# Moving the attention weights' loads and products forward in a conditioned sequence mixer and transformer block

## The chip, the cores and the metric

The kernel runs on the 8 cores of one Trainium2 chip. Every core works on 16 of the 128 sequences and holds its own copy of all weights; the cores exchange nothing. The metric is the device time in microseconds of the slowest core.

## The reference, cut to what matters

Each sequence has 64 tokens of 256 features and one condition vector of 256 numbers. Layer 0 makes a small mixing network for each sequence out of its condition. Layer 1 is a transformer block whose norms are scaled and shifted by the condition (FiLM).

```
h  = gelu(layernorm(cond) @ W1 + b1)              # the conditioner's first layer
a1, bb1, a2, bb2 = split(h @ W2 + b2, 4)          # W2: 256 x 8192, the 8 MB stream of weights
y  = gelu((x @ a1) @ bb1)                         # rank 8, for each sequence
x  = x + (y @ a2) @ bb2
n  = film(rmsnorm(x), cond, film1_w)
Q, K, V = n @ q_w + q_b, n @ k_w + k_b, n @ v_w + v_b
x  = x + softmax(Q @ K.T / 16) @ V @ proj_w + proj_b
n  = film(rmsnorm(x), cond, film2_w)
x  = x + gelu(n @ mlp_w1 + b) @ mlp_w2 + b
```

The attention weights are fused before use: `g = q_w @ k_w.T / 16` takes the place of Q and K, and `vp = v_w @ proj_w` that of V and the projection. The biases go through the same weights and become one vector for the scores, one for the values and one for the output. None of these products depends on x.

## The kernel before, in words

Each engine runs one list of instructions, written out by hand, in order; semaphores tie the lists together. No planner reorders anything. SP issues all loads on one queue (L372 to L393). In order: the first quarter of W2 (`w2c_in[0]`, 2 MB, four pieces of 512 KB, with the condition and the small vectors behind the first piece), x (1 MB, `x_in`), quarters 1 and 2 (2 MB each), the last quarter (three pairs of 512 KB and two ends of 256 KB), film1's weights `film_raw[0]` (512 KB), `qk_sb` (512 KB), `vp_in_sb` (512 KB), and then mlp_w1 (1 MB), film2's weights (512 KB) and mlp_w2 (1 MB).

TensorE (its block begins at L907, its list of calls at L1213) consumes the stream piece by piece in `factor` (L983, the products at L989) and `last_factor` (L994, at L1003), turns the factors round (`a_transpose`, `order_b`, `order_half`), and applies them: `to_rank` (L1019), `from_rank` (L1038) and `from_rank_half` (L1056). The two calls of `from_rank_half` give the second layer-0 product in two halves of the features; the second half completes x after layer 0 (`x1`). The call ahead of it in the list is `film_products(0)` (L1068, products at L1077), which waits for film1's weights. So the second half is queued behind film1's load.

Behind `from_rank_half(1)` the list of before has `film_transpose(0)`, `score_weights()` (g, L950), `mean_square(0, 0)` and `mean_square(0, 1)` (L1092, L1096), `bias_products()` (L973), `value_weights()` (vp, L950), `bias_transpose()` (L980), `film_products(1)`, and then `keys(0)` (L1106), `values(0)` and the rest of attention for four chunks of 256 tokens, and the MLP.

For chunk 0, the way from x to `keys(0)` goes through five engines' lists: VectorE adds the second half to x (`mixed(0, 1)`, L706), ScalarE squares it (L503), TensorE sums the squares over the features (`mean_square(0, 0)`, L1092), ScalarE makes the inverse root (L509, L512), VectorE multiplies and adds (`norm_film`, L720 and L723, after GpSimd's product `gain`, L437) and rounds the result (`high_h1`, L736). Between `norm_film(0, 0)` and `high_h1(0)` VectorE's list has `bias_evacuate` (L673).

`keep_busy(n)` (L1208) is n products of 128x128 ones into a bank that nobody reads: idle products.

## Time and profile before

| | us |
|---|---|
| median of 3 runs (lowest to highest) | 122.36 (122.05 to 123.81) |
| the profiled execution, its own time | 122.77 |
| its span on the slowest cores (6 and 7) | 121.0 |
| spans of all eight cores | 119.0 to 121.0 |
| TensorE busy in the span | 104.0 (86%) |
| VectorE / ScalarE / GpSimd busy | 65.9 / 56.4 / 12.9 |
| read from HBM | 13.99 MB, all between 1 and 49 us |

The span runs from the first to the last instruction of a core; the profiled execution took 1.77 us more than the span of its slowest core. All rows are of core 6 where nothing else is said. Each fp32 product is recorded as two matmuls, so x16 in a row of L989 is 8 instructions.

### The profile page before, as it was taken

Reading aid. Unit: us, or ns where it says so; the run is one execution under the profiler, and the core shown is the slowest. Engines: PE = TensorE matmul, PEld = TensorE weight load, DVE = VectorE, ACT = ScalarE, POOL = GpSimd, SP = SyncE. Lnnn points to the kernel's source line nnn. Section 1 sums busy time; section 2 is a strip of 40 time slices with the busy share of each in tenths; the row PEclk is TensorE's granted clock in tenths of the full one; section 3 lists DMA queues with packets and bytes.
Section 4 is the critical chain, followed back from the end, with each engine's and each line's share of the span. In section 5 each row is a group of like instructions: output and inputs, shape, how many; then the busy total and the mean of one; then the engine's idle time right before and its main releaser. Section 6 shows DMA issues by size and latency. Waiting matters only on the chain.

```text
span 121.0 us, 2055 instructions; the slowest of 8 cores (119.0 to 121.0 us)
## 1 busy us (share of the span) xinstructions
PE 104.0 (86%) x774; PEld 78.4 (65%) x774; DVE 65.9 (55%) x149; ACT 56.4 (47%) x122; POOL 12.9 (11%) x28
## 2 busy tenths in 40 slices
PE   0049968499889997999999799999999999999890
PEld 0047523144566755999987788788888888888580
DVE  0162011000114789999899999785398468302861
ACT  4052010014622498878887549787993055002400
POOL 7000000000003292000044000240000000000000
PEclk9999999955899999999999999999999999999999
DMA  2999999999999992000000000000000130000004
GB/s 60 291 264 303 316 356 299 340 320 356 322 326 324 324 336 104 5 3 0 5 0 0 0 0 0 5 0 0 0 0 0 50 129 3 0 0 0 0 0 173
DMA packets 4377, 15.17 MB, mean 125 GB/s; under 512 B 504, under 2 KB 776, under 8 KB 3984
## 3 DMA queue, kind: packets, MB, share of 16 engines
q1 hardware_dynamic: 4368, 15.04, 38.8%
q8 instruction: 6, 0.10, 0.3%
q14 instruction: 3, 0.02, 0.1%
HBM read 13.99 MB, written 1.05 MB: 124 GB/s over the span
## 4 chain that ended last, share of the span: by engine, by line
PE 66%; DMA 14%; DVE 9%; SPq 4%; ACT 2%; issue 2%; DVEq 0%
DMA stream<-cond_w 14%; PE ps_q L911 7%; PE ps_q L912 7%; PE ps_q L913 7%; PE ps_c L911 6%; PE ps_c L912 6%; PE ps_c L913 6%; PE ps_c L1106 4%; DVE stream L723 4%; PE ps_q L989 3%; SPq L375 3%; PE ps_c L1153 2%; DVE stream L720 2%; PE ps_q L1003 2%; PE ps_c L1044 2%
## 5 line engine op out<-in xcount | busy, mean ns | idle before, releaser
L554 ACT ACTIVATE x_sb<-ps_q,head_sb 128x512 f32<-128x512 f32 x16 | 11.0, 689 | 16.5 <-PE ps_q L913 16.5
L794 DVE TENSOR_TENSOR gelu_lo<-x_sb,gelu_hi 128x512 fp32r<-128x512 f32 x16 | 11.8, 739 | 3.7 <-ACT x_sb L554 2.9
L911 PE MATMUL ps_c<-gelu_hi,w_hi 128*128 128x512 f32 (+1 forms) x34 | 12.9, 380 | 0.7 <-DVE gelu_lo L794 0.7
L437 POOL TENSOR_TENSOR stream<-stream,film_sb 128x512 f32<-128x512 f32 x8 | 9.6, 1214 | 32.7 <-DVE stream L784 30.4
L911 PE MATMUL ps_q<-h_hi,w_hi 128*128 128x512 f32 x32 | 13.0, 405 | 0.0
L912 PE MATMUL ps_c<-gelu_hi,w_lo 128*128 128x512 f32 (+1 forms) x34 | 12.8, 377 | 0.0
L913 PE MATMUL ps_c<-gelu_lo,w_hi 128*128 128x512 f32 (+1 forms) x34 | 12.8, 377 | 0.0
L912 PE MATMUL ps_q<-h_hi,w_lo 128*128 128x512 f32 x32 | 12.5, 390 | 0.0
L913 PE MATMUL ps_q<-h_lo,w_hi 128*128 128x512 f32 x32 | 12.5, 390 | 0.0
L989 PE MATMUL ps_q<-stream,hid 128*32 128x256 f32 x96 | 9.6, 531 | 2.0 <-DMA stream<-cond_w 2.0
L677 DVE COPY a_sb<-ps_c 128x256 f32<-128x256 f32 x2 | 0.8, 424 | 17.9 <-PE ps_c L1016 17.9
L791 DVE CAST gelu_hi<-x_sb 128x512 fp32r<-128x512 f32 x8 | 3.4, 428 | 9.1 <-ACT x_sb L554 7.6
L911 PEld LDWEIGHTS ps_c<-gelu_hi,w_hi 128*128 128x128 f32 x34 | 6.4, 188 | 2.3 <-DVE gelu_lo L794 1.1
L723 DVE TENSOR_TENSOR stream<-stream,film_sb 128x512 f32<-128x512 f32 x8 | 7.7, 964 | 0.3
L989 PEld LDWEIGHTS ps_q<-stream,hid 128*32 128x32 f32 x96 | 3.1, 138 | 6.8 <-issue 3.5
L720 DVE TENSOR_TENSOR stream<-stream,rstd 128x512 f32<-128x512 f32 x8 | 6.0, 752 | 2.2 <-ACT rstd L512 2.2
L913 PEld LDWEIGHTS ps_c<-gelu_lo,w_hi 128*128 128x128 f32 x34 | 6.4, 188 | 1.2
L912 PEld LDWEIGHTS ps_c<-gelu_hi,w_lo 128*128 128x128 f32 x34 | 6.4, 188 | 1.2
L911 PEld LDWEIGHTS ps_q<-h_hi,w_hi 128*128 128x128 f32 x32 | 6.0, 188 | 1.3
L913 PEld LDWEIGHTS ps_q<-h_lo,w_hi 128*128 128x128 f32 x32 | 6.0, 188 | 1.3
L912 PEld LDWEIGHTS ps_q<-h_hi,w_lo 128*128 128x128 f32 x32 | 6.0, 188 | 1.1
L919 PE MATMUL ps_q<-ident,cond_n 16*128 16x16 f32 x2 | 0.4, 258 | 6.9 <-DVE cond_n L639 6.9
(156 smaller groups left out, 208.2 us busy)
## 6 DMA issues: line engine op xcount, KB each, us to landing
stream<-cond_w SPq DMA_DIRECT2D x15, 512.0 KB, 16.6
stream<-mlp_w SPq DMA_DIRECT2D x2, 1024.0 KB, 19.8
x_sb<-x_t SPq DMA_DIRECT2D x1, 1024.0 KB, 12.6
film_raw<-film SPq DMA_DIRECT2D x2, 512.0 KB, 19.1
out_t<-gz SPq DMA_DIRECT2D x3, 256.0 KB, 2.2
stream<-cond_w SPq DMA_DIRECT2D x2, 256.0 KB, 18.6
qk_sb<-qk_t SPq DMA_DIRECT2D x1, 512.0 KB, 18.7
vp_in_sb<-v_t_proj SPq DMA_DIRECT2D x1, 512.0 KB, 20.2
```

Source lines behind the costliest of these rows:

```text
L375: sp.dma_start(w2c_sb(m)[:, k, odd].rearrange("p g d -> p (g d)"), w2c_d[m, k, odd]).then_inc(w2c_in[m][k][odd], 16)
L437: pool.tensor_tensor(per_seq(to), per_seq(x1[c]), of_film(f, 0, c), ALU.mult).then_inc(gain_done[f], 1)
L554: act.activation(gelu_f[:, n % UR, :], u_slot[n % UR][:, :], ACT.Gelu, bias=cols["mlp_b1"][:, j:j + 1]).then_inc(gelu_done, 1)
L720: dve.tensor_tensor(h, h, rstd[n][c % 2][:, :].unsqueeze(1).broadcast_to([P, KT, C]), ALU.mult).then_inc(scaled[n], 1)
L723: dve.tensor_tensor(per_seq(h), per_seq(h), of_film(n, 1, c), ALU.add).then_inc(h_done[n], 1)
L791: dve.tensor_copy(gelu_hi[:, n % UR, :], gelu_f[:, n % UR, :]).then_inc(gelu_hi_done, 1)
L794: dve.tensor_tensor(gelu_lo[:, n % UR, :], gelu_f[:, n % UR, :], f32(gelu_hi[:, n % UR, :]), ALU.subtract).then_inc(gelu_lo_done, 1)
L911: pe.matmul(outp, w_hi, r_hi, start=start, stop=False)
L912: pe.matmul(outp, w_lo, r_hi, start=False, stop=False)
L913: return pe.matmul(outp, w_hi, r_lo, start=False, stop=stop)
L989: last = pe.matmul(factor_ps[m][32 * g:32 * g + 32, :], hid[:, k, odd, :], w2c_sb(m)[:, k, odd, g, :], start=False, stop=ends)
L1106: pe.matmul(half(ps_c[c], e), g[:, k, e * P:(e + 1) * P], hi[:, k, :], start=(k == 0 and g is g_hi), stop=False)
```

## The change: loads, products and idle products

Loads: `qk_sb` and `vp_in_sb` are issued directly behind x, ahead of quarter 1 of W2; their place behind film1's weights is empty. Products: `score_weights` and `value_weights` stand behind `factor_open(2)`, `bias_products` and `bias_transpose` between the pieces of quarter 1. The banks for g and vp become `ps_c[1]` and `ps_c[0]`, which `from_rank` writes later, so `from_rank` now waits until g and vp are split into their high and low parts. ScalarE's and VectorE's parts of this work move in their lists likewise. Idle products: seven at the start of TensorE's list, seven behind the transposes of the condition, seven behind the first `a_transpose`, and one ahead of the third piece of quarter 2.

```diff
--- before.py
+++ after.py
@@ -206,7 +206,7 @@
         def half(ps, n):
             return ps[:, n * C:(n + 1) * C]
 
-        g_ps, vp_ps = ps_q[2], ps_q[3]
+        g_ps, vp_ps = ps_c[1], ps_c[0]
         bias_rows_ps = ps_q[0][0:3 * P // 4, 0:D]
         bias_ps = ps_q[0][:, D:D + KT * 3 * P // 4].rearrange("p (k b) -> p k b", k=KT)
         const_ps = ps_q[0][:, NV:NV + 1]
@@ -380,13 +380,13 @@
                             sp.dma_start(b2_sb[:, :, :], b2_d).then_inc(b2_in, 16)
                 if m == 0:
                     sp.dma_start(x_t[:, :, :, :], x_d).then_inc(x_in, 16)
+                    sp.dma_start(qk_sb[:, :, :, :], qk_d).then_inc(qk_in, 16)
+                    sp.dma_start(vp_in_sb[:, :, :, :], vp_d).then_inc(vp_in, 16)
             for n in range(3):
                 sp.dma_start(last_rows(n // KT, n % KT), w2c_pairs_d[n]).then_inc(pairs_in[n], 16)
             for odd in range(2):
                 sp.dma_start(last_rows(KT - 1, KT - 1, odd), w2c_ends_d[odd]).then_inc(ends_in[odd], 16)
             sp.dma_start(film_raw[0][:, :, :], film_d[0]).then_inc(film_in[0], 16)
-            sp.dma_start(qk_sb[:, :, :, :], qk_d).then_inc(qk_in, 16)
-            sp.dma_start(vp_in_sb[:, :, :, :], vp_d).then_inc(vp_in, 16)
             sp.wait_ge(factor_mm, 1)
             sp.dma_start(w1_raw, w1_d).then_inc(w1_in, 16)
             sp.dma_start(film_raw[1][:, :, :], film_d[1]).then_inc(film_in[1], 16)
@@ -555,6 +555,8 @@
                                bias=cols["mlp_b1"][:, j:j + 1]).then_inc(gelu_done, 1)
 
             factor_evacuate(0)
+            g_evacuate()
+            vp_evacuate()
             factor_evacuate(1)
             ordered_evacuate()
             for c in range(NCH):
@@ -567,13 +569,11 @@
             ordered_half(1)
             square(0, 0)
             square(0, 1)
-            g_evacuate()
             inv_rms(0, 0)
             square(0, 2)
             square(0, 3)
             high(0, 0)
             high(0, 1)
-            vp_evacuate()
             high(0, 2)
             inv_rms(0, 1)
             high(0, 3)
@@ -819,6 +819,10 @@
 
             a_evacuate(0)
             own_rows(0)
+            g_low()
+            vp_low()
+            bias_evacuate()
+            bias_vectors()
             a_evacuate(1)
             own_rows(1)
             for c in range(NCH):
@@ -830,13 +834,9 @@
             mixed(2, 1)
             mixed(3, 1)
             square_sum(0, 1)
-            g_low()
             norm_film(0, 0)
-            bias_evacuate()
             high_h1(0)
             low_h1(0)
-            bias_vectors()
-            vp_low()
             film_evacuate(1)
             square_sum(0, 2)
             norm_film(0, 1)
@@ -906,6 +906,11 @@
 
         @block.tensor
         def _(pe):
+            def keep_busy(n):
+
+                for _ in range(n):
+                    pe.matmul(ps_q[0][:, 0:P], ones_f[:, :], ones_f[:, :], start=True, stop=True)
+
             def three(outp, w_hi, w_lo, r_hi, r_lo, start=True, stop=True):
 
                 pe.matmul(outp, w_hi, r_hi, start=start, stop=False)
@@ -913,11 +918,15 @@
                 return pe.matmul(outp, w_hi, r_lo, start=False, stop=stop)
 
 
+            pe.wait_ge(memset_done, 7)
+            keep_busy(7)
             pe.wait_ge(ident_made, 1)
             pe.wait_ge(cond_step, 3)
             for k in range(KT):
                 last = pe.transpose(cond_ps[:, k * B:(k + 1) * B], cond_n[:, k * P:(k + 1) * P], ident[0:B, 0:B])
             last.then_inc(cond_turned, 1)
+
+            keep_busy(7)
 
             def factor_open(m):
 
@@ -954,13 +963,11 @@
             def score_weights():
 
                 pe.wait_ge(qk_in, 16)
-                pe.wait_ge(factor_out, 3)
                 fused_product(g_ps, wq_t, wk_t, g_mm)
 
             def value_weights():
 
                 pe.wait_ge(vp_in, 16)
-                pe.wait_ge(b_done, 3)
                 fused_product(vp_ps, wv_t, wp, vp_mm)
 
             def bias_products():
@@ -1039,6 +1046,8 @@
 
                 pe.wait_ge(b_done, 1)
                 pe.wait_ge(y_done, 1)
+                pe.wait_ge(g_lo_done, 1)
+                pe.wait_ge(vp_lo_done, 1)
                 for d in range(KT):
                     for c in range(NCH):
                         last = pe.matmul(half(ps_c[c], d), b_sb[0][rows_of(c), d * P:(d + 1) * P], y_sb[0][rows_of(c), :],
@@ -1118,8 +1127,6 @@
                 if c == 0:
                     pe.wait_ge(fused_step, 4)
                     pe.wait_ge(film_done[0], 1)
-                if c == 1:
-                    pe.wait_ge(g_lo_done, 1)
                 hi, lo = in_pair(h_hi, c), in_pair(h_lo, c)
                 for j in range(TT):
                     if c >= 2:
@@ -1205,11 +1212,6 @@
                                      gelu_lo[:, n % UR, rows], start=(n == tiles[0]), stop=(n == tiles[1]))
                     last.then_inc(tail_mm, 1)
 
-            def keep_busy(n):
-
-                for _ in range(n):
-                    pe.matmul(ps_q[0][:, 0:P], ones_f[:, :], ones_f[:, :], start=True, stop=True)
-
             factor_open(0)
             factor_open(1)
             pe.wait_ge(hid_done, 2 * KT)
@@ -1221,21 +1223,29 @@
             for k in range(KT):
                 for odd in range(2):
                     factor(0, k, odd)
+            pe.wait_ge(const_done, 1)
             a_transpose(0)
+            keep_busy(7)
             to_rank(0)
             factor_open(2)
-            for k in range(KT):
-                for odd in range(2):
-                    factor(1, k, odd)
+            score_weights()
+            value_weights()
+            factor(1, 0, 0)
+            bias_products()
+            factor(1, 0, 1)
+            bias_transpose()
+            factor(1, 1, 0)
+            factor(1, 1, 1)
             order_b()
             factor(2, 0, 0)
             from_rank()
             factor(2, 0, 1)
+            pe.wait_ge(fused_step, 4)
+            keep_busy(1)
             factor(2, 1, 0)
             factor_open(3)
             factor(2, 1, 1)
             a_transpose(1)
-            pe.wait_ge(const_done, 1)
             keep_busy(2)
             last_factor(0, 0)
             to_rank(1)
@@ -1250,12 +1260,8 @@
             film_products(0)
             from_rank_half(1)
             film_transpose(0)
-            score_weights()
             mean_square(0, 0)
             mean_square(0, 1)
-            bias_products()
-            value_weights()
-            bias_transpose()
             film_products(1)
             keys(0)
             values(0)
```

SP's queue, where the two loads move. `stream<-cond_w` is W2, `qk_sb` and `vp_in_sb` are the attention weights, `film_raw` is film1's weights first and film2's later:

```order
 L382 DMA x_sb<-x_t 128x2048
+L383 DMA qk_sb<-qk_t 128x1024
+L384 DMA vp_in_sb<-v_t_proj 128x1024
 L375 DMA stream<-cond_w 128x1024 x8
-L384 DMA stream<-cond_w 128x1024 x3
-L386 DMA stream<-cond_w 128x512 x2
-L387 DMA film_raw<-film 128x1024
-L388 DMA qk_sb<-qk_t 128x1024
-L389 DMA vp_in_sb<-v_t_proj 128x1024
+L386 DMA stream<-cond_w 128x1024 x3
+L388 DMA stream<-cond_w 128x512 x2
+L389 DMA film_raw<-film 128x1024
```

Both loads now stand ahead of thirteen pieces of W2 and of film1's weights; the total up to and with film1 and the two loads is the same.

TensorE between the end of the stream and the first `keys`, before (L1064 is `from_rank_half(1)`, L950 the two fused products, L1092 and L1096 the mean squares, L973 and L980 the biases, L1077 the FiLM products):

```order
L1077 MATMUL ps_q<-film_raw,head_sb 32x128 x8
L1064 MATMUL ps_c<-y_sb,b_sb 128x256 x4
L1083 MATMUL ps_q<-ident,film_rows 128x128
L950 MATMUL ps_q<-qk_sb 128x256 x4
L1092 MATMUL ps_c<-sq_0,ones_f 128x256 x2
L1096 MATMUL ps_c<-row_1,ones_f 128x256
L973 MATMUL ps_q<-qk_sb,bias_cols 32x256 x2
L973 MATMUL ps_q<-vp_in_sb,bias_cols 32x256
...
L950 MATMUL ps_q<-vp_in_sb 128x256 x4
L980 MATMUL ps_q<-ident,bias_rows 128x96 x2
L1077 MATMUL ps_c<-film_raw,head_sb 32x128 x8
L1106 MATMUL ps_c<-h_hi,g_hi 128x256
```

And in the changed kernel, where the same functions stand nine lines further down (`from_rank_half(1)` is L1073):

```order
L1086 MATMUL ps_q<-film_raw,head_sb 32x128 x8
L1073 MATMUL ps_c<-y_sb,b_sb 128x256 x4
L1092 MATMUL ps_q<-ident,film_rows 128x128
L1101 MATMUL ps_c<-sq_0,ones_f 128x256 x2
L1105 MATMUL ps_c<-row_1,ones_f 128x256
L1086 MATMUL ps_c<-film_raw,head_sb 32x128 x8
L1115 MATMUL ps_c<-h_hi,g_hi 128x256
L1115 MATMUL ps_c<-h_hi,g_lo 128x256
```

L950's eight products, L973's six and L980's two are gone from this place; between the mean squares and the first `keys` only the FiLM products of film2 are left.

VectorE on the way from x to `keys(0)`, as a difference (L720 and L723 are `norm_film(0, 0)`, L736 and L745 the two parts that `keys(0)` reads):

```order
 L714 TENSOR_TENSOR row_1<-sq_1 128x256
-L727 SCALAR_TENSOR_TENSOR g_lo<-ps_q,g_hi 128x512
 L720 TENSOR_TENSOR stream<-stream,rstd_0 128x512
 L723 TENSOR_TENSOR stream<-stream,film_sb 128x512
-L673 COPY bias_rows<-ps_q 96x256
 L736 CAST h_hi<-stream 128x2x256
 L745 TENSOR_TENSOR h_lo<-stream,h_hi 128x2x256
-L664 TENSOR_SCALAR t_bias<-ps_q 128x2
-L665 TENSOR_SCALAR vp_hi<-ps_q 128x2x2
-L666 TENSOR_TENSOR att_bias<-ps_q,head_sb 128x2
-L668 SCALAR_TENSOR_TENSOR vp_lo<-ps_q,vp_hi 128x2x2
-L732 TENSOR_TENSOR vp_lo<-ps_q,vp_hi 128x2x256
```

All of it went to a place ahead of the second `a_evacuate`, early in the stream.

## Rows read from the trace of the kernel before

**Rows 1.** The cores: span and mean granted TensorE clock of each.
```profile
core 1: 120.5 us, clock 1.000
...
core 4: 119.0 us, clock 1.000
...
core 6: 121.0 us, clock 0.972
core 7: 121.0 us, clock 0.986
```

**Rows 2.** The page, part 2: busy share of the DMA engines in 40 slices, tenths.
```profile
DMA  2999999999999992000000000000000130000004
```

**Rows 3.** The timeline of SP's queue: start, us, what was issued.
```profile
18.96 1.52 SPq L387 DMA_DIRECT2D film_raw<-film  x1
...
21.20 3.78 SPq L389 DMA_DIRECT2D vp_in_sb<-v_t_proj  x1
```

**Rows 4.** The DMA view, issues: size, and us from issue to landing.
```profile
film_raw<-film SPq DMA_DIRECT2D x1, 512.0 KB, 18.5
...
vp_in_sb<-v_t_proj SPq DMA_DIRECT2D x1, 512.0 KB, 20.2
```

**Rows 5.** The timeline of TensorE: start, us, form, count [idle before, releaser].
```profile
32.72 0.61 PE L1211 MATMUL ps_q<-ones_f 128*128 128x128 f32 x4
...
38.91 0.65 PE L1077 MATMUL ps_q<-film_raw,head_sb 128*32 128x128 f32 x16
39.49 0.71 PE L1064 MATMUL ps_c<-y_sb,b_sb 32*128 32x256 f32 x8
...
40.30 1.89 PE L950 MATMUL ps_q<-qk_sb 128*128 128x256 f32 x8
42.03 1.03 PE L1092 MATMUL ps_c<-sq,ones_f 128*128 128x256 f32 x4
...
43.58 0.41 PE L973 MATMUL ps_q<-qk_sb,bias_cols 128*32 128x256 f32 x2
...
47.50 0.64 PE L1077 MATMUL ps_c<-film_raw,head_sb 128*32 128x128 f32 x16
48.07 0.39 PE L1106 MATMUL ps_c<-h_hi,g_hi 128*128 128x256 f32 x1
```

**Rows 6.** The timeline of TensorE on core 1, the end of the stream.
```profile
38.52 0.65 PE L1077 MATMUL ps_q<-film_raw,head_sb 128*32 128x128 f32 x16 [0.99 <-DMA film_raw<-film]
39.10 0.71 PE L1064 MATMUL ps_c<-y_sb,b_sb 32*128 32x256 f32 x8
```

**Rows 7.** The same on core 4, whose clock never fell.
```profile
37.63 0.71 PE L1064 MATMUL ps_c<-y_sb,b_sb 32*128 32x256 f32 x8
```

**Rows 8.** The timelines of ScalarE and VectorE on the way to the first keys.
```profile
40.73 1.15 ACT L503 ACTIVATE sq<-stream 128x512 f32<-128x512 f32 x2 [1.43 <-DVE stream L706]
...
44.12 1.23 DVE L720 TENSOR_TENSOR stream<-stream,rstd 128x512 f32<-128x512 f32 x1 [0.57 <-ACT rstd L512]
...
46.72 0.41 DVE L673 COPY bias_rows<-ps_q 96x256 f32<-96x256 f32 x1
47.05 0.41 DVE L736 CAST h_hi<-stream 128x512 fp32r<-128x512 f32 x1
```

**Rows 9.** Windows: stretch, length, PE, PEld, DVE, ACT, POOL busy, PEclk, DMA, GB/s.
```profile
20.70:24.00 3.30, 1.28 (x16) 0.32 (x16) 0.00 (x0) 0.00 (x0) 0.00 (x0) 1.00 0.93 322
24.00:30.90 6.90, 6.46 (x44) 2.93 (x45) 0.00 (x0) 2.83 (x6) 0.00 (x0) 0.51 1.02 339
...
39.50:48.10 8.60, 7.98 (x66) 5.30 (x62) 7.45 (x14) 6.20 (x12) 4.67 (x4) 1.00 0.75 260
```

**Rows 10.** Windows on core 7, the same columns.
```profile
27.30:30.70 3.40, 1.92 (x20) 0.83 (x20) 0.00 (x0) 1.63 (x5) 0.00 (x0) 1.00 1.02 359
30.70:34.10 3.40, 3.37 (x34) 2.62 (x38) 0.42 (x1) 1.28 (x1) 0.00 (x0) 0.50 0.97 322
```

**Rows 11.** Windows on core 4, the same columns.
```profile
26.00:29.40 3.40, 2.19 (x28) 0.83 (x20) 0.00 (x0) 2.06 (x4) 0.00 (x0) 1.00 0.99 328
```

## The prediction

> **What bounds the kernel now.** I read the spans of the cores first. They differ by 2.0 us, and the two longest are of cores whose mean clock is below 1; core 4, at full clock, needs 119.0 us [rows 1]. Then the page's DMA row: all sixteen engines are busy from slice 2 to slice 15, so up to about 45 us bytes are what the loads wait for [rows 2]. Then TensorE's list at the end of the stream. `film_products(0)` waits for film1's weights, and `from_rank_half(1)` stands behind it. I call the start of `from_rank_half(1)` T0. It is 39.49 us on core 6 [rows 5], 39.10 on core 1 [rows 6] and 37.63 on core 4 [rows 7]. Span less T0 is 81.5, 81.4 and 81.4: whatever happens before T0, the rest of the program takes 81.4 to 81.5 us. So the change can be judged by two questions: what does it do to T0, and what to the time after it?
>
> On core 1, T0 is set by the loads: TensorE waits 0.99 us for film1's weights [rows 6]. On core 6 they landed at 18.96 + 18.5 = 37.46 [rows 3, 4], 1.45 us before TensorE came to them at 38.91 [rows 5]; core 6 was late because its clock had fallen to half from 24.0 to 30.9 [rows 9].
>
> **T0: the two loads ahead of the stream.** The queue is in order and backlogged [rows 2]. Before, film1's weights, qk and vp are its 512 KB neighbours behind W2. Afterwards qk and vp are ahead of W2's last three quarters, and film1's weights are last of the same set of bytes. So they land where vp landed before: 21.20 + 20.2 = 41.40 on core 6 [rows 3, 4], 3.94 us later than they did. Everything of W2 behind x is late by about as much, and nothing hides it: the pieces arrive at the pace of the queue, and TensorE already waits for the last of them on core 1. `film_products(0)` takes 39.49 - 38.91 = 0.58 us [rows 5], so T0 becomes 41.40 + 0.58 = 41.98, **+2.49 us**. Core 6 keeps its lateness as slack for this; a core that was bound by the loads pays the whole shift. The bounds: +1.45 if the 1.05 MB of the two loads take 2.9 us, the pace of 359 GB/s in core 7's window [rows 10] (37.46 + 2.9 + 0.58 = 40.94); +4.4 if the clock falls once more near the end of the stream and costs the 1.9 us by which core 6's T0 lay behind core 4's. I take 2.49, the row of the core that sets the end.
>
> The early part costs nothing by this reckoning. Two idle products took 0.61 us [rows 5], so each group of seven takes 2.1 us, or 4.3 at half clock. The first group runs before the condition is there. The second delays the conditioner's first layer, the third stands ahead of `to_rank(0)`, and the fused products, the biases and ScalarE's and VectorE's parts follow; all of it ends before or between the pieces of quarter 1, which now land some 3 us later. That wait and the later waits for pieces are the cover. Without it, at half clock, 8.6 us of idle products and 2 x 5.65 us of the moved ones would hold up quarter 1; T0 keeps what TensorE cannot catch up, which I leave to rival D.
>
> **After T0: what no longer stands in the way.** TensorE's removed work here is large: L950 from 40.30 to 42.03, and L973, L950 and L980 with a wait from 43.58 to 47.50, together 5.65 us [rows 5]. But `keys(0)` needs chunk 0's normed x, and that chain is what remains:
> - `mean_square(0, 0)` needs the square, the first of two in the row that starts at 40.73, so done at 40.73 + 1.15/2 = 41.31 [rows 8]. It started at 42.03, behind g's products [rows 5]. Gain 0.7.
> - The inverse root and `norm_film` (from 44.12 to 46.72) keep their lengths [rows 8]. `bias_evacuate` between 46.72 and 47.05 is gone. Gain 0.33.
> - The rounded x is there at 47.05 + 0.41 = 47.46 [rows 8], while `keys(0)` started at 48.07, behind the bias transposes and `film_products(1)` [rows 5]. These no longer stand late, so `keys(0)` follows the rounding. Gain 0.6.
>
> Sum **1.6 us**. The bounds are 0.9, if the first 0.7 is lost again in `norm_film`, which then lies further under GpSimd's products, and 5.65, if TensorE's work were the bound all through. I take 1.6, since each link has its row. g's and vp's low parts leave VectorE too, but `norm_film(0, 0)` waited 0.57 for the root [rows 8]; what they gave is in the chain above already. From `keys(0)` on, the lists are the same.
>
> T0 and these links together: 121.0 + 2.49 - 1.6 = 121.9 us of span, 123.7 with the 1.77 us that the profiled execution had beyond its span; that execution was 0.41 above the median, so 123.2 on the median's footing. I call this **case A**.
>
> **The clock behind T0.** The removed products did one thing more: they kept TensorE at work while the norm was made. Between 39.50 and 48.10 it was busy 7.98 us of 8.60, at full clock [rows 9]. Now the stretch from the end of `from_rank_half(1)` (0.64 behind T0, at 42.6) to `keys(0)` (48.07 + 2.49 - 1.6 = 49.0) is 6.4 us long and holds FiLM's transpose (0.1, between 40.20 and 40.30), L1092 with its neighbour L1096 (43.58 - 42.03 = 1.55) and L1077 (0.57), 2.2 us in all [rows 5]. Where the clock fell before: on core 6 after 3.30 us with 1.28 busy [rows 9], on core 7 after 3.40 us with 1.92 busy [rows 10]. Core 4 had 2.19 of 3.40 and kept it [rows 11]. The new stretch has 2.2 in 6.4, quieter and longer than any of these. So I expect the clock at 1.2 GHz when `keys(0)` starts, on most cores, on the slow ones too. It came back on core 7 after 3.4 us of nearly unbroken work at half speed [rows 10], on core 6 after 6.9 [rows 9]. `keys(0)`, `values(0)` and what follows are bound by TensorE, so half of that stretch is lost: 1.7 to 3.4 us, less what already ran out in the quiet part. I take 1.8, near core 7's row. That gives 123.2 + 1.8 = **125.0, case B, my forecast**, with 124.3 to 126.6 as its own range.
>
> The Trainium skill, page TensorE: Matmul & The Clock Gate, section A second HAM failure mode: psum-queue depth-cycling, tells of a kernel in which TensorE pauses briefly between groups of products, so that its clock goes to and fro and the work between pauses pays for each return. By that rule every core pays, and the time is B's 125.0; by core 4's row alone, a paused engine that kept its clock, it is A's 123.2. The trace agrees with the rule on cores 6 and 7 and differs on core 4.
>
> **The rivals.**
> - **A**, 123.2 (122.5 to 124.2): the shift and the return as above, but the clock holds. For it: core 4. Against it: the new stretch is the quietest of them. It needs all slow cores to keep their clock, since the slowest counts. Chance 0.31.
> - **C**, faster: TensorE's own work, not the norm's chain, is the bound between T0 and `keys(0)`, and all 5.65 us come off. For it: 7.98 busy of 8.60 [rows 9]. Then the span is 121.0 + 2.49 - 5.65 = 117.8, the time 119.2, faster by 2.6%. It decides when `keys(0)` could start 4.9 us earlier behind T0, which is what 119.9 needs. Against it: the chain of squares, root, norm and rounding, 6.7 us of rows from 40.73 to 47.46 [rows 8], of which only the 1 us above was spent waiting on moved work. Chance 0.06, with all mixed ways to gain something.
> - **D**, far slower: the clock falls near the end of the stream and again behind T0. The first fall costs the 1.9 us that it cost core 6, as the stream now has no slack behind the loads: 125.0 + 1.9 = 126.9. For it: cores 6 and 7 fell in the stream. Against it: the late loads leave TensorE waiting anyway, which swallows part of a slow stretch. Chance 0.10.
> - The change may not do what it says: if the two loads land behind their products' turn, the products hold up quarter 1. They land behind x, in order, some 3 us ahead of quarter 1, so the hold-up could be no more than the 5.65 us of products less those 3 us, and TensorE has the waits of later pieces to catch up. That ends within D's range. It is in D's chance.
>
> **The numbers.** B 0.53, A 0.31, D 0.10, C 0.06. Predicted: B's 125.0. 2% is 2.4 us, so faster means below 119.9 and slower above 124.8; that is about what a measurement of this kernel can tell from no change. Below 122.6 lies C and a small part of A, above 126.8 half of D and the far end of B; so 122.6 to 126.8 should hold eight times in ten. Faster: most of C, 0.04. Slower: three quarters of B and D, with a little from the rest, 0.53. The remaining 0.43 is A, a quarter of B and the edge of C.
>
> **What would show it.** Film1's weights landing at about 41 us on all cores, and TensorE waiting for them with a row "<-DMA film_raw", shows the shift; T0 near 39 would refute it. `keys(0)` some 7.0 us behind T0, where it was 8.58 [rows 5], shows the return; 4 us would be C. A window at 0.50 in the 5 us behind the start of `keys(0)`, with L1106's successors at twice their length, shows B; 1.00 on all cores shows A. The part behind `keys(0)` should keep its length on a core whose clock holds. The prediction is wrong if the chain between T0 and `keys(0)` is shorter by more than I count, or if quarter 1's new cover is not enough and T0 goes beyond 43.

## The result and the profile after

| | before | after |
|---|---|---|
| median of 5 runs each, us (lowest to highest) | 122.05 (121.95 to 123.81) | 127.61 (126.50 to 127.98) |
| ratio of the times, 95% interval | | 1.045 [1.040, 1.050] |
| profiled execution / its longest span, us | 122.77 / 121.0 | 127.57 / 125.8 |
| T0 on the core that sets the end, us | 39.49 | 42.95 |
| T0 to `keys(0)`, us | 8.58 | 7.63 |

The changed kernel is 4.5% slower, 0.8 us beyond the upper end of the range. Ratios here and below leave out executions in which a whole die ran slow, so a ratio need not be the quotient of two medians; the profiled execution of after counts as one of these, but its time (127.57 us) and longest span (125.8) lie among those of the other four (126.50 to 127.98, and 124.7 to 126.2). The profiled executions differ by 4.80 us, and the whole of it can be read off three points of one core's list. In after every step stands nine lines further down: `from_rank_half(1)` is L1073, `film_products` L1086, `keys` L1115.

The cores of after, span and mean granted TensorE clock (the answer to [rows 1]):

```profile
core 1: 122.2 us, clock 0.986
core 2: 125.8 us, clock 0.973
core 3: 121.4 us, clock 0.986
...
core 5: 125.8 us, clock 0.973
core 6: 125.6 us, clock 0.973
```

The page's rows of clock and DMA (40 slices, tenths; the answer to [rows 2]):

```profile
PEclk9999999999999998559999999999999999999999
DMA  3999899999999930000000000000000040000004
```

The loads fill slices 2 to 14 of 3.1 us, up to about 44 us, where before it was 45. The clock falls in slices 16 to 18, behind T0. The spans lie 4.4 us apart, where before they lay 2.0 apart. Three cores (2, 5 and 6) form a late group. The cause is early in TensorE's list. Its timeline on core 5 of after, one of that group (start, us, form, count; L912 is the idle products, L996 `factor`, L959 the fused products):

```profile
7.26 3.36 PE L912 MATMUL ps_q<-ones_f 128*128 128x128 f32 x14
...
15.01 3.64 PE L996 MATMUL ps_q<-stream,hid 128*32 128x256 f32 x32
...
19.44 1.73 PE L912 MATMUL ps_q<-ones_f 128*128 128x128 f32 x14
...
22.73 1.99 PE L959 MATMUL ps_c<-qk_sb 128*128 128x256 f32 x8
24.56 1.89 PE L959 MATMUL ps_c<-vp_in_sb 128*128 128x256 f32 x8
26.38 0.64 PE L996 MATMUL ps_q<-stream,hid 128*32 128x256 f32 x8
...
42.38 0.64 PE L1086 MATMUL ps_q<-film_raw,head_sb 128*32 128x128 f32 x16
42.95 0.71 PE L1073 MATMUL ps_c<-y_sb,b_sb 32*128 32x256 f32 x8
```

And on core 1 of after, one of the early ones, the same list:

```profile
6.75 2.24 PE L912 MATMUL ps_q<-ones_f 128*128 128x128 f32 x14
...
11.31 1.93 PE L996 MATMUL ps_q<-stream,hid 128*32 128x256 f32 x32
...
17.32 1.99 PE L959 MATMUL ps_c<-qk_sb 128*128 128x256 f32 x8
...
20.98 0.64 PE L996 MATMUL ps_q<-stream,hid 128*32 128x256 f32 x8
...
25.18 0.64 PE L996 MATMUL ps_q<-stream,hid 128*32 128x256 f32 x8 [1.01 <-DMA stream<-cond_w]
...
39.71 0.71 PE L1073 MATMUL ps_c<-y_sb,b_sb 32*128 32x256 f32 x8
```

On core 5 the idle group took 3.36 us where 14 records at full speed take 1.73, and quarter 0 took 3.64 instead of 1.93. So TensorE reached quarter 1 at 26.38, 5.4 us later than core 1. I call this point V, the first product of `factor(1, 0, 0)`. From V to T0 core 5 shows no wait for a load at all; core 1 does. Film1's weights were in SBUF at 21.75 + 18.8 = 40.55 on core 5, issue and landing by the timeline of SP and the DMA view, 1.8 us before TensorE asked for them:

```profile
21.75 1.86 SPq L389 DMA_DIRECT2D film_raw<-film  x1
...
film_raw<-film SPq DMA_DIRECT2D x1, 512.0 KB, 18.8
```

On core 1 they were there at 21.86 + 16.9 = 38.76, 0.95 before T0. So on the cores that set the end the late T0 is TensorE's, not the load's. Core 6 of before had reached V at 19.59:

```profile
12.71 3.64 PE L989 MATMUL ps_q<-stream,hid 128*32 128x256 f32 x32
...
19.59 1.07 PE L989 MATMUL ps_q<-stream,hid 128*32 128x256 f32 x16
```

Core 5 of after is 6.79 us later at this point: 3.65 are the products of g and vp (22.73 to 26.38), and 3.14 lie ahead of them, where the idle groups stand. From V to T0 core 6 of before took 19.90 us, with waits of 1.38 and 0.62 us for pieces and a stretch at half speed [rows 9]; core 5 of after took 16.57. That gave 3.33 back, and 3.46 stayed. Core 4 of after was late in another way (T0 42.54): it reached V at 22.03, waited 0.93 us for a piece of the last quarter and then ran at a granted clock of 0.53 from 35 to 38.

Behind T0, the windows of core 5 of after (stretch, length, PE, PEld, DVE, ACT, POOL busy, PEclk, DMA, GB/s; compare [rows 9]):

```profile
42.95:46.00 3.05, 2.10 (x17) 1.13 (x13) 2.53 (x8) 1.15 (x2) 0.97 (x1) 1.00 0.69 255
46.00:49.20 3.20, 1.28 (x19) 0.67 (x18) 2.46 (x3) 3.13 (x7) 3.20 (x4) 1.00 0.02 8
49.20:52.60 3.40, 2.02 (x9) 2.05 (x10) 3.30 (x7) 2.18 (x5) 0.95 (x1) 0.51 0.00 0
52.60:56.00 3.40, 3.40 (x18) 3.40 (x17) 1.88 (x4) 1.23 (x3) 0.00 (x0) 0.50 0.00 0
56.00:60.00 4.00, 4.00 (x43) 3.60 (x42) 2.58 (x8) 3.10 (x10) 0.00 (x0) 0.99 0.01 2
```

The clock falls to 1.2 GHz just before `keys(0)` and is back after 56 us. It fell behind T0 on all eight cores. What TensorE and VectorE did there on core 5 of after (the answer to [rows 5] and [rows 8]):

```profile
44.87 1.13 PE L1101 MATMUL ps_c<-sq,ones_f 128*128 128x256 f32 x4 [0.95 <-ACT sq L503]
46.41 0.70 PE L1105 MATMUL ps_c<-row,ones_f 128*128 128x256 f32 x2 [0.41 <-DVE row L714]
...
50.58 0.55 PE L1115 MATMUL ps_c<-h_hi,g_hi 128*128 128x256 f32 x1 [2.90 <-DVE h_hi L736]
...
47.06 0.74 DVE L720 TENSOR_TENSOR stream<-stream,rstd 128x512 f32<-128x512 f32 x1 [0.70 <-ACT rstd L512]
47.84 1.42 DVE L723 TENSOR_TENSOR stream<-stream,film_sb 128x512 f32<-128x512 f32 x1
49.29 1.15 DVE L736 CAST h_hi<-stream 128x512 fp32r<-128x512 f32 x1
...
45.03 5.12 POOL L437 TENSOR_TENSOR stream<-stream,film_sb 128x512 f32<-128x512 f32 x4 [2.33 <-DVE film_sb L699]
```

Between its few products TensorE now waits: 0.95, 0.41 and 2.90 us. The rounding (L736) takes 1.15 us where it took 0.41 [rows 8]: 0.86 us of it lies under GpSimd's four `gain` products, which run from 45.03 to 50.15. In before they ended at 46.24, ahead of the rounding.

The sum on the core that sets the end: T0 +3.46 (39.49 to 42.95), T0 to `keys(0)` -0.95, and the clock +2.29 (span less T0 is 82.85 against 81.51, a rise of 1.34 although 0.95 came off). The clock's part is thus a remainder; `keys(0)` to `keys(1)` alone took 6.55 us on this core, where it was 4.11. 3.46 - 0.95 + 2.29 = 4.80.

### The profile page after: what moved, and what is told of

Its sections match the earlier page's. It is cut to its first block, busy times and chain, and to the rows that moved or that the text cites. A ratio compares the mean times of both kernels' runs of the same rounds, so it can differ in the third digit from the quotient of the medians.

```text
span 125.8 us, 2142 instructions; the slowest of 8 cores (121.4 to 125.8 us)
## 1 busy us (share of the span) xinstructions
PE 111.7 (89%) x818; PEld 87.9 (70%) x818; DVE 66.7 (53%) x149; ACT 56.5 (45%) x122; POOL 13.3 (11%) x28
## 3 DMA queue, kind: packets, MB, share of 16 engines
q1 hardware_dynamic: 4368, 15.04, 36.1%
## 4 chain that ended last, share of the span: by engine, by line
PE 78%; DVE 11%; DMA 3%; ACT 3%; issue 2%; SPq 0%; DVEq 0%; ACTq 0%
PE ps_q L916 7%; PE ps_q L917 7%; PE ps_q L918 7%; PE ps_q L996 6%; PE ps_c L916 6%; PE ps_c L917 5%; PE ps_c L918 5%; PE ps_q L912 5%; PE ps_c L1115 4%; DVE stream L723 3%; DMA cond_sb<-cond_head 3%; PE ps_c L959 3%; PE ps_c L1160 2%; PE ps_q L939 2%; PE ps_c L1120 2%
## 5 line engine op out<-in xcount | busy, mean ns | idle before, releaser
L912 PE MATMUL ps_q<-ones_f 128*128 128x128 f32 x52 | 10.4, 364 | 3.0 <-POOL film_mul L427 3.0
L912 PEld LDWEIGHTS ps_q<-ones_f 128*128 128x128 f32 x52 | 9.2, 266 | 3.6 <-POOL film_mul L427 3.0
L996 PE MATMUL ps_q<-stream,hid 128*32 128x256 f32 x96 | 8.9, 470 | 0.0
L723 DVE TENSOR_TENSOR stream<-stream,film_sb 128x512 f32<-128x512 f32 x8 | 7.7, 964 | 0.3
L1115 PE MATMUL ps_c<-h_hi,g_hi 128*128 128x256 f32 x16 | 5.2, 341 | 2.9 <-DVE h_hi L736 2.9
```

The costliest lines, as they stand in the source:

```text
L723: dve.tensor_tensor(per_seq(h), per_seq(h), of_film(n, 1, c), ALU.add).then_inc(h_done[n], 1)
L912: pe.matmul(ps_q[0][:, 0:P], ones_f[:, :], ones_f[:, :], start=True, stop=True)
L996: last = pe.matmul(factor_ps[m][32 * g:32 * g + 32, :], hid[:, k, odd, :], w2c_sb(m)[:, k, odd, g, :], start=False, stop=ends)
L1115: pe.matmul(half(ps_c[c], e), g[:, k, e * P:(e + 1) * P], hi[:, k, :], start=(k == 0 and g is g_hi), stop=False)
```

## The experiments

Three theories on T0: L, the loads (film1 lands later); M, TensorE's own moved products; I, the early idle products. Two behind T0: Q, the clock falls because the stretch is quiet; P, GpSimd's products stretch the norm. Ratios are against runs of the kernel before on the same chip; the median of those was 122.4 us for the first four kernels, 122.1 for the next four and 123.6 for the last two.

### Early idle products out of the changed kernel

```diff
-            pe.wait_ge(memset_done, 7)
-            keep_busy(7)
...
-            keep_busy(7)
...
             a_transpose(0)
-            keep_busy(7)
             to_rank(0)
```

> The changed kernel without its three early groups of seven idle products; loads and products stay where the change put them. Theory I (the early idle products make the slow cores late: on cores 2, 5 and 6 the second group ran at half clock for 3.36 us ahead of the conditioner's first layer, and T0 was 42.6 to 42.9 although film1's weights had landed by 39.2 to 40.6): the first layer starts at about 7.9 us again, T0 of the slowest core falls to 40.5 to 41.5, and the time from 127.6 to about 126. Theory L (the loads set T0, as the prediction had it): T0 and the time stay within 0.5 us of the changed kernel's. Theory M (the moved products are the burden: without early idle products they run at half clock on more cores): T0 is 43 or later and the time 127 to 129.

Measured 127.27 us, 1.038 [1.029, 1.046]; T0 from 40.34 to 43.22. The time and the latest T0 fit L and M, and theory I falls: without the idle groups, cores 1, 3 and 4 come as late as cores 2, 5 and 6 of after, with film1's weights there at 39.5 to 40.5, 2.5 us and more ahead of T0, which speaks against L on them. Quarter 0 starts at 12.87 on core 1 of this kernel, earlier than core 5's 15.01, but the clock is still low when g's product comes (start, us, form, count):

```profile
12.87 3.64 PE L992 MATMUL ps_q<-stream,hid 128*32 128x256 f32 x32
...
18.23 1.94 PE L1032 MATMUL ps_c<-x_sb,a_sb 128*32 128x256 f32 x16 [0.52 <-DVE a_sb L677]
...
21.25 3.74 PE L955 MATMUL ps_c<-qk_sb 128*128 128x256 f32 x8
24.82 1.89 PE L955 MATMUL ps_c<-vp_in_sb 128*128 128x256 f32 x8
26.64 0.64 PE L992 MATMUL ps_q<-stream,hid 128*32 128x256 f32 x8
```

g's product took 3.74 us, nearly twice its 1.99. So the idle groups cost time where they run slowly and bring about as much where they end the slow stretch. V is 26.64 here and T0 43.22, 16.58 later.

### The quiet stretch filled

```diff
             film_transpose(0)
+            keep_busy(3)
             mean_square(0, 0)
+            keep_busy(1)
             mean_square(0, 1)
             film_products(1)
+            keep_busy(9)
             keys(0)
```

> The changed kernel with 13 more idle products between the end of the stream and the first keys (3 behind FiLM's transpose, 1 between the mean squares, 9 behind the second FiLM products, about 0.25 us each, in time in which TensorE waited 0.95, 0.41 and 2.90 us). Theory Q (the clock falls because that stretch is quiet, and keys and values pay): the clock stays at 1.00 on most cores between 46 and 56 us, keys(0) to keys(1) takes 4.1 us as before instead of 5.7 or more, and the time falls by 1.6 to 2.5 us to 125.0 to 126.0. If the fall has another cause than the quiet stretch: the same fall, and 127.6 or more.

Measured 125.84 us, 1.026 [1.019, 1.033]: 1.8 us less than after. Windows of core 7 of this kernel behind its T0, 42.27 (columns as above):

```profile
45.30:48.50 3.20, 3.01 (x35) 2.29 (x34) 2.46 (x3) 3.11 (x7) 3.20 (x4) 1.00 0.21 84
48.50:51.90 3.40, 2.70 (x22) 2.41 (x21) 3.30 (x7) 2.35 (x6) 0.98 (x1) 1.00 0.00 0
```

The clock stays at 2.4 GHz, `keys(0)` to `keys(1)` is 4.25 to 4.29 us (5.37 to 6.61 in after, 4.11 on most cores of before), and span less T0 is 80.53 on core 7 and at most 80.93 on six others. Core 1 needed 82.32, but TensorE's last product started 77.67 us behind T0 there and 77.68 on core 5, so the rest lies in the last stores. Q holds. The rule cited in the prediction, the Trainium skill, page TensorE: Matmul & The Clock Gate, section A second HAM failure mode: psum-queue depth-cycling, agrees with the trace here in that the fall came on all eight cores of after (mean clock 0.972 to 0.986); a clock that goes to and fro does not show in the clock row of after, which has one fall.

### The two loads alone, in the kernel before

```diff
                     sp.dma_start(x_t[:, :, :, :], x_d).then_inc(x_in, 16)
+                    sp.dma_start(qk_sb[:, :, :, :], qk_d).then_inc(qk_in, 16)
+                    sp.dma_start(vp_in_sb[:, :, :, :], vp_d).then_inc(vp_in, 16)
...
             sp.dma_start(film_raw[0][:, :, :], film_d[0]).then_inc(film_in[0], 16)
-            sp.dma_start(qk_sb[:, :, :, :], qk_d).then_inc(qk_in, 16)
-            sp.dma_start(vp_in_sb[:, :, :, :], vp_d).then_inc(vp_in, 16)
```

> The kernel before with only the two loads moved behind x; all products stay where they were. Theory L: film1's weights land 1.1 to 3.9 us later, T0 follows on every core to 39.3 to 41.2, and the time is 123.0 to 124.5 (before 122.05). Theory I: the loads cost at most what film1's weights lie behind TensorE, 0.5 us or less on the slowest core, 122.0 to 122.6.

Measured 125.54 us, 1.024 [1.017, 1.031]. All eight cores move: T0 from 40.74 to 42.30 (before 37.27 to 39.49), film1's weights from 39.2 to 40.5, and everything behind T0 as before (8.58, 4.1, 81.3 to 81.5). The loads by themselves cost about 3 us, more than half of what the whole change costs, and more than theory L allowed (123.0 to 124.5 us). T0 lies 1.1 to 2.2 us behind film1's landing, not 0.6, as TensorE reached film1's products after they could start. The pieces of quarter 1 come later too: TensorE waits for them on every core, up to 2.06 us for one, and runs most of them, and `from_rank` behind them, at half speed (on core 0 `from_rank` in part). Core 7, whose T0 is the latest:

```profile
29.92 2.09 PE L1044 MATMUL ps_c<-y_sb,b_sb 32*128 32x256 f32 x16
```

In after this step (L1053) takes 1.15 us on cores 1 and 5. On five cores the mean clock shows it, 0.945 to 0.959; on cores 1, 3 and 6 it reads 1.000, though L1044 takes 2.06 to 2.09 us there too. Why TensorE is at half speed on all eight cores here is not settled.

### The three early idle groups alone, in the kernel before

```diff
+            pe.wait_ge(memset_done, 7)
+            keep_busy(7)
...
+            keep_busy(7)
...
+            pe.wait_ge(const_done, 1)
             a_transpose(0)
+            keep_busy(7)
             to_rank(0)
...
             a_transpose(1)
-            pe.wait_ge(const_done, 1)
```

> The kernel before with only the three early groups of seven idle products (at the start, behind the condition's transposes, behind the first turn of the factor). Theory I: on the cores where the second group runs at half clock the first layer starts 2.4 us later and quarter 0 ends 2 us later, T0 of the slowest core is up to 1 us later or the same, since the stream's later pieces give time to catch up; 122 to 123. Rival (a clock that is up early pays): cores that ran quarter 0 at half clock run it at full, T0 is at film1's landing plus 0.6 on all cores, and the time is 120.5 to 121.5.

Measured 122.72 us, 1.006 [1.001, 1.011], T0 37.22 to 39.26. By themselves they cost 0.6%, by the interval 1.1% at most; the rival, that a clock which is up early pays (120.5 to 121.5), falls.

### Both edits of the first two experiments in the changed kernel

```diff
-            keep_busy(7)
...
             film_transpose(0)
+            keep_busy(3)
             mean_square(0, 0)
+            keep_busy(1)
             mean_square(0, 1)
             film_products(1)
+            keep_busy(9)
```

> The changed kernel without the early idle products and with the 13 idle products in the quiet stretch: the two edits of the first runs together. If the stretch's price and the lateness of T0 are separate terms that add up: T0 of the slowest core stays at 42 to 43.3, span less T0 is 80.6 to 80.9 as with the 13 products alone, and the time is 127.3 - 1.8 = 125.5. If the early idle products matter once the stretch behind is repaired, it differs from 125.8 by over 1 us.

Measured 126.06 us, 1.033 [1.026, 1.040]; T0 up to 43.38, span less T0 80.6 to 80.9, as with the stretch filled alone. The two parts stay separate, but only 1.2 us came off, not the expected 1.8: without the early idle groups span less T0 had been 82.0 to 82.1 on the slowest cores (1, 3 and 4), not 82.85.

### The gains held back, the stretch filled

GpSimd's products for chunks 1 to 3 wait until chunk 0 is rounded; the last group of idle products is 5 instead of 9.

```diff
+                if f == 0 and c in (1, 2):
+                    pool.wait_ge(h1_hi_done, 1)
+                if f == 0 and c == 3:
+                    pool.wait_ge(h1_lo_done, 2)
                 to = (h1, h2)[f][c]
```

> The changed kernel with idle products in the quiet stretch (3, 1 and 5), and GpSimd's products for chunks 1 and 2 held until chunk 0's rounding is done, for chunk 3 until chunk 1's low part is done. Theory P (the return was 0.94 us and not 1.6 because chunk 0's rounding ran beside GpSimd's product and took 1.15 us where it takes 0.41 alone; the norm's two steps are stretched too): VectorE's multiply, add and rounding fall from 0.74, 1.41 and 1.15 to about 0.68, 0.69 and 0.41, keys(0) starts 6.1 to 6.4 us behind T0 where it was 7.64, and the time is 125.84 - 1.4 = 124.2 to 124.8. Rival (the rounding is long for another reason, or the held products are late for the next chunks): 7.6 us behind T0, or a later keys(1), and 125.5 to 126.5.

Measured 124.76 us, 1.022 [1.014, 1.030]. VectorE on core 1 of this kernel:

```profile
46.59 0.69 DVE L724 TENSOR_TENSOR stream<-stream,rstd 128x512 f32<-128x512 f32 x1 [0.71 <-ACT rstd L516]
47.32 0.69 DVE L727 TENSOR_TENSOR stream<-stream,film_sb 128x512 f32<-128x512 f32 x1
48.04 0.43 DVE L740 CAST h_hi<-stream 128x512 fp32r<-128x512 f32 x1
...
49.31 1.07 DVE L718 TENSOR_TENSOR row<-sq 128x256 f32<-128x256 f32 x1
50.30 1.53 DVE L724 TENSOR_TENSOR stream<-stream,rstd 128x512 f32<-128x512 f32 x1
```

P holds: the same three rows take 1.81 us instead of 3.31, and T0 to `keys(0)` is 6.14 us on seven cores (7.06 on core 3). The end of this execution is set by core 1, which reached V at 21.56 and ran the pieces behind it partly at half speed (T0 42.48). A little returns as a debt: chunk 1's rows lie beside the held products now, and `keys(0)` to `keys(1)` takes 4.55 instead of 4.26. The Trainium skill, page SBUF — State Buffer, section SBUF: two separate sides, says that VectorE and GpSimd share a pair of ports that one instruction locks for its whole length, and counts a VectorE instruction with two SBUF inputs among those that need it. L727 at 0.69 us alone and 1.42 beside a gain (L723 in after) agrees with that.

### The gains held back in the kernel before

```diff
+                if f == 0 and c in (1, 2):
+                    pool.wait_ge(h1_hi_done, 1)
+                if f == 0 and c == 3:
+                    pool.wait_ge(h1_lo_done, 2)
```

> The kernel before with GpSimd's products held in the same way. If VectorE's chain beside GpSimd bounds the stretch to keys(0) there too: keys(0) starts 7.3 us behind T0 where it was 8.58, and the time falls by 1.2 to about 121.1. If TensorE's own 5.65 us of products are the bound behind that (the prediction's rival C at its place): keys(0) starts 7.9 to 8.1 us behind T0 and the time is 121.8 to 122.0, no difference that three rounds can show.

Measured 121.77 us, 0.9985 [0.994, 1.003]: the same. T0 to `keys(0)` falls only to 7.75 to 8.37, since TensorE's late products fill that stretch: on core 1 of this kernel the rounding ends at 45.87 and `keys(0)` starts at 46.91, without a wait behind those products.

### Idle products at the stream's waits, in the kernel before

```diff
+            pe.wait_ge(const_done, 1)
+            keep_busy(2)
             factor(1, 1, 0)
+            keep_busy(2)
             factor(1, 1, 1)
...
+            keep_busy(2)
...
+            keep_busy(1)
...
-            pe.wait_ge(const_done, 1)
```

> The kernel before with seven more idle products at four waits for pieces in the stream (two ahead of the third and the fourth piece of quarter 1, two ahead of the third of quarter 2, one ahead of its last). If the falls of the clock in the stream set the slowest core's T0 (39.5 where film1's weights allow 38.0): fewer cores below 1.00 between 20 and 35 us, T0 at film1's landing plus 0.6 to 0.9, time 121.0 to 121.8. Rival (idle products cost more on the cores that are at half clock than the falls they avoid): T0 of the slowest core 39.5 or later and 122.4 or more.

Measured 123.74 us, 1.012 [1.004, 1.021]. Cores 1, 2 and 3 have T0 at 40.0 to 40.6 with film1's weights there at 36.1 to 36.4 and a mean granted clock of 0.998 to 1.000. On core 3 the first added group took 1.22 us for 4 records, where 4 took 0.61 before [rows 5]. So added work was paid at double price where the rows were slow, as the rival said, and the time is the rival's too (122.4 or more).

### TensorE's burden without the loads, in the kernel before

```diff
             to_rank(0)
             factor_open(2)
+            pe.wait_ge(const_done, 1)
+            keep_busy(20)
...
             a_transpose(1)
-            pe.wait_ge(const_done, 1)
```

By then a rule had shown in the traces. On 13 cores of after and of the kernels with its products (cores 2, 5, 6 of after; 1, 3, 4, 5 without the early idle groups; 0, 7 with the stretch filled; 0, 3, 4, 5 with both edits) TensorE has no wait for a load between V and T0, and T0 less V is 16.57 or 16.58 on each (one more, core 3 with the stretch filled, had 16.72). This kernel tests whether TensorE's list alone makes that.

> The kernel before with 20 idle products behind factor_open(2), ahead of quarter 1's products: TensorE's burden of the moved products (about 5 us) without the early loads; the products of g, vp and the biases stay late. Theory V (when TensorE reaches quarter 1 late, the list from there to T0 takes a fixed 16.57 us without one wait for a load, as on every such core of the runs so far): quarter 1's first product at 24.5 to 26.2 instead of 19.6 to 21.3, T0 at 41.1 to 42.8, no TensorE wait for a load between them, film1's weights at 36.6 to 38.5 as before, time 124.8 to 126.0. Rival W (the waits for pieces, 0.5 to 2.4 us a core, and the slack of core 6 swallow most of it): T0 at most 41 on every core, time 122.5 to 124.0.

Measured 125.77 us, 1.020 [1.013, 1.027]. No core waits for a load behind V, T0 less V is 14.53 or 14.54 on all eight, and T0 lies from 38.38 to 43.04. The distance is 2.03 less than in after, where the biases' products and one more idle product stand in that stretch. It holds at full speed only: core 5 of before has the same list and no wait either, and took 16.25, 1.71 more, since its quarter 1 ran at half speed (3.64 us instead of 1.93). Core 3, whose T0 is the latest, with film1's weights there at 37.90:

```profile
21.74 6.83 PE L1211 MATMUL ps_q<-ones_f 128*128 128x128 f32 x40
28.50 1.93 PE L989 MATMUL ps_q<-stream,hid 128*32 128x256 f32 x32
...
43.04 0.71 PE L1064 MATMUL ps_c<-y_sb,b_sb 32*128 32x256 f32 x8
```

V came at 23.84 to 28.50, later than expected on four cores, as the idle products ran partly at half speed there (6.83 us for 40 records, against 4.73 on cores 4 and 6). The time fits theory V and not W: some 5 us of work ahead of quarter 1 cost 2% with no load moved. So either half of the change is enough for 2 to 2.4%. On T0 they do not add: its latest is 42.30 with the loads, 43.04 with the burden and 42.95 with both, as on the late cores of after the early products fill the waits that the late loads open. The rest of the 4.5% is the clock behind T0.

### Only g early

```diff
+                    sp.dma_start(qk_sb[:, :, :, :], qk_d).then_inc(qk_in, 16)
...
             factor_open(2)
+            score_weights()
...
             film_transpose(0)
-            score_weights()
             mean_square(0, 0)
             mean_square(0, 1)
             bias_products()
             value_weights()
-            bias_transpose()
             film_products(1)
             keys(0)
+            bias_transpose()
             values(0)
```

g's parts on ScalarE and VectorE move forward with it, the biases' part on VectorE moves behind the rounding, and the gains are held back as above.

> A mix: from the kernel before, qk's load alone goes behind x and g's product alone ahead of quarter 1; vp and the biases stay late but behind the mean squares and, for VectorE's parts, behind the rounding; GpSimd's gains 1 to 3 are held back. Theory V with half of each burden: film1's weights 1.0 to 1.9 us later than before (38 to 40), quarter 1's first product at 22 to 24.7, T0 at 39 to 41.3, T0 to keys(0) 6.2 to 7.0, span less T0 79.9 to 80.6, clock held behind T0; time 121.0 to 123.0, the same as before or up to 1% faster. Rival X (the late products bound the stretch behind T0, or the clock falls in it): T0 to keys(0) above 7.5 or keys(0) to keys(1) above 5, time 123.5 to 125.

Measured 125.38 us (124.21 to 128.11), 1.011 [1.004, 1.018]. T0 39.31 to 40.87 as V expected, but rival X holds behind it: T0 to `keys(0)` is 7.58 and `keys(0)` to `keys(1)` 5.62 to 5.68 (4.11 before), as `values(0)` waits on core 6 of this kernel:

```profile
45.95 1.99 PE L954 MATMUL ps_q<-vp_in_sb 128*128 128x256 f32 x8
47.88 0.64 PE L1081 MATMUL ps_c<-film_raw,head_sb 128*32 128x128 f32 x16
48.45 0.39 PE L1110 MATMUL ps_c<-h_hi,g_hi 128*128 128x256 f32 x1
...
51.43 0.39 PE L915 MATMUL ps_q<-vp_hi,h_hi 128*128 128x258 f32 x1 [1.12 <-DVE vp_lo L736]
```

vp's product ends just ahead of `keys(0)`, so the late products are the bound again, and vp's low part comes late for `values(0)`. No version here beats the kernel before.

## Why the prediction was wrong

**T0, +2.49: too small, and its cause was another on the cores that count.** The step that failed is "The early part costs nothing by this reckoning", with the waits for pieces as its cover. On cores 2, 5 and 6 of after TensorE reached quarter 1 at 26.0 to 26.4 and never waited for a load again; T0 is V + 16.57, so what makes V later makes T0 later by as much. The cover was real on other cores only (1.01 us of wait in core 1's row). Idle products of about their length in their place, with no load moved, brought T0 to 43.04. The prediction had named the case, half speed for idle and moved products, and left it to D at 0.10. The row that spoke for it was not used: quarter 0 of before takes 3.49 to 3.64 us on every core, where after shows 1.93 at full speed. The low speed at the start was the usual case, not the mishap. D's own fall near the end of the stream came on core 4, which does not set the end.

**The loads: right in kind, its size by the wrong row.** Film1's weights were to land where vp had landed, 3.94 us later. Their mean over the cores went from 37.39 to 39.47, 2.1 later (2.5 with the loads alone). That is nearer the lower bound, 2.9. Why vp's place in the old order is a poor guide to it stays open. With the loads alone T0's latest rose by 2.81, from 39.49 to 42.30, near the 2.49, but with TensorE, not film1's landing, last on every core, so the nearness is chance. The sign that was to show the shift, a wait "<-DMA film_raw", is on no core of after. The prediction had said what would make it wrong: "if quarter 1's new cover is not enough and T0 goes beyond 43". T0 reached 42.95 in after, just short of it, and 43.38 in a variant.

**The return, -1.6: the direction right, the size 0.95.** The lower bound, 0.9, was met, but not by its reason, a longer `norm_film` under GpSimd's products: `norm_film` got shorter, 2.60 to 2.23 us from its start to the next step. It was the rounding that grew, 0.41 to 1.15 us, which the sum had at its old length. With the gains held back the return is 2.44 (8.58 to 6.14).

**The clock, +1.8: right, a little small.** B said most cores, and all eight fell; 2.29 us on the core that sets the end, and 1.8 us of time came back when the stretch was filled. The prediction's 81.4 to 81.5 us behind T0 came from three cores; all eight of before have 81.35 to 81.83. A, where the clock holds, fell. C fell: TensorE's work was not the bound behind T0 once it was gone.

All three sizes missed to the same side: 1.0 + 0.65 + 0.5 us, against the 2.6 us between forecast and time; the remaining 0.5 is the 0.41 us by which the profiled execution of before stood above the median used then, and rounding.

## What to carry to other kernels

Work moved into a wait is free only on the cores that have this wait, and only up to its length: write down, for the slowest core, when TensorE arrives and when the load does, at the speed that the rows there show. If an engine has no wait for a load left between two points, the distance between them is the same on every core that runs it at full speed (16.57 us here), and everything put ahead of it is paid in full. Work taken out of a stretch that waits for other engines leaves a quiet engine and exposes the chain beside it; fill the stretch and look at who shares that chain's ports before counting the gain.

## What the runs showed of the hardware

The granted-clock column can read 1.00 where TensorE's rows have twice their length. Windows of core 5 of after:

```profile
7.00:11.00 4.00, 4.00 (x20) 3.96 (x20) 2.47 (x17) 0.68 (x1) 0.00 (x0) 1.00 1.02 320
11.00:15.00 4.00, 4.00 (x14) 3.11 (x13) 0.00 (x0) 0.77 (x4) 0.00 (x0) 1.00 1.02 308
```

The first holds the idle group of 3.36 us (1.73 at 19.44), the second is followed by quarter 0 at 3.64 (1.93 on core 1). Later too: on core 1 of the kernel with the two loads alone the column reads 1.00 from 29 to 32 us, where L1044 takes 2.09. So the row lengths tell the speed, not the column. TensorE was busy for all 8 us of these two windows, and quarter 0 behind them still ran at half speed, while on core 1 an idle group of the same size was followed by full speed: the same instructions ended the slow stretch on some cores and not on others. What decides this was not settled.
